# Eight more of each tile's sixty-four key page transfers issued by ScalarE

## The chip, the core and the metric

The kernel runs on one core of one Trainium2 chip. The metric is device time of one execution in microseconds (us); lower is better. The engines are TensorE (PE, matrix products), VectorE (DVE), ScalarE (ACT), GpSimd (POOL) and SyncE (SP); here SP does nothing but wait for semaphores, read page numbers into registers and issue transfers (DMAs). Each engine runs its own instructions in their written order, and engines meet only at semaphores.

## The reference

Two layers with residuals over x of 64 sequences x 32 tokens x 512 channels. The first is attention with a paged cache, and it takes nearly all the time:

```python
q, k, v = (einsum(x, W) for W in (Wq, Wk, Wv))     # 32 query heads, 8 key/value heads, D = 128
q, k = rope(rmsnorm(q)), rope(rmsnorm(k))
k_all = concat([k_cache[block_table], k])          # 16 pages of 32 keys, then the 32 new ones
v_all = concat([v_cache[block_table], v])
probs = softmax(where(valid, q @ k_all.T * SCALE, -1e30))
x = x + (probs @ v_all) @ Wo.T
x = x + layer1(x)                                  # small: two products, a gelu, masks
```

`block_table` names, for each sequence, 16 of 64 pages. All sums are in float32 accuracy: most operands are split into a rounded high part and the remainder (names in H and L), and products take three matrix products.

## The kernel before

The work is cut into 4 passes p (two key/value heads and eight query heads each) by 16 tiles t (four sequences, b = 0 to 3), 64 tiles T in all. A tile has eight slots u, one for each sequence and key/value head: u = 2b and u = 2b + 1 read the keys of sequence b. The tile function of each engine is written out by hand; `pairs` loops over two tiles at a time (an even and an odd one), and writes tiles 0, 1, 14 and 15 of a pass out apart, since new weights come in there: at tile 15 the projection's (`wh` on ACT, `wl` on DVE), at tile 1 the output product's (`woh`, `wol`).

**A slot.** PE does the scores of slot u (L1112 into pS), turns the probabilities of u - 1 (L1183), does a share of the next tile's projections or of the last tile's output product, and multiplies the probabilities of u - 2 with the values (L1202 into pO). DVE masks the scores (L839, `masked`), finishes the copy of pO (`otl`) and scales the probabilities (`norm`). ACT copies pO of slot u - 3 (`oth`, L636 OTH), takes the exponentials of u (`exp`, L652), copies the turned probabilities of u - 1 (`pt`, L636 PTS), and in some slots copies a projection (`projected`), a turned query (`qth`) or an input. POOL fetches value rows by indirect DMA, and applies the rotation.

**The key pages.** The keys of a pass lie in HBM in `kd`, already split in H and L, 64 KB a page. Buffer KK holds the 4 x 16 pages of one tile; there is no second one. The pages of sequence b can come for tile T + 1 as soon as PE's scores of slot 2b + 1 of tile T are done (semaphore `t_s`), and must be there at slot 2b of tile T + 1 (semaphore `d_k[b]`). Each page is one DMA (`load_k`, L283 to L291): L286 reads page numbers from buffer PAGE into registers, and for each page L290 works out the address and issues. The batches before the change:

- b = 0 and b = 2 of the next tile: SP, in that order, late in the tile (L470, L473, L479);
- b = 3 of this tile: SP, early in the tile (L428), since its buffer is freed by the last slot of the tile before;
- b = 1 of the next tile: ACT, four pages in each of slots 3 to 6 (L736 to L745), after `pt` of the slot.

**SP's order in a tile.** Rotation table (L328) and input (L277; it waits until DVE's `xl` at the end of the tile before has read the last one), batch 3, then in an even tile a chunk of raw keys for the next pass into KIN (L436; passes 0 to 2 only; ACT's `kh` reads it in slot 4 of the same tile, and DVE's `kl` after that), in an odd one the store of that chunk (L307). Then `acc_out` writes the running sum of two tiles ago to HBM (L340), waits until it has landed (L343), and `acc_in` reads the next (L335). Then batch 0, batch 2. In tile 1 of a pass L332 (`more_wo`) loads three pieces of output weights between these, in tile 15 L281 loads the projection weights.

Of the kernel before, what the change touches and what calls it, by code (L numbers as in the profile page):

```python
# [14 lines left out]
PAGES, PSIZE, NPP = 64, 32, 16  # L15
# [16 lines left out]
UN = 2 * BT  # L32
# [24 lines left out]
def cond_resid_kernel(nc, x, xT, wqkv, wo, norm_w, kT, vc, pages, table, lens, lens_b, sess_c, sess_b, chan, seq,  # L57
                      w_sess, b_sess, w2, b2, cst, out):
    ctx = ExitStack()
    with ctx:  # L60
# [3 lines left out]
        def sem(name):  # L64
            return ctx.enter_context(nc.semaphore(name))
# [100 lines left out]
        t_s, t_pt, t_pv, t_qkv, t_op, t_qt = (sem("t_" + n) for n in ("s", "pt", "pv", "qkv", "op", "qt"))  # L166
# [7 lines left out]
        v_step, g_step, s_step, a_step = (sem(n) for n in ("v_step", "g_step", "s_step", "a_step"))  # L174
# [29 lines left out]
        def known(t):  # L204

            return t if isinstance(t, int) else -1

        def done(T, u):

            return T * UN + (u + 1)  # L210
# [36 lines left out]
        def pieces(p, k):  # L247

            return p * PIECES + (k + 1)
# [26 lines left out]
        def load_x(e, t):  # L276
            e.dma_start(XR[:, :, :], xT[bass.ds(t, 1)].rearrange("a p c n -> p (a c) n")).then_inc(d_xr, 16)  # L277

        def load_w(e, p, k):
            src = piece(wqkv[bass.ds(p, 1)].rearrange("a p c n -> p (a c) n"), k)  # L280
            e.dma_start(AREAS[AREA[k]], src).then_inc(d_w[AREA[k]], 16)  # L281

        def load_k(e, p, t, b, lo, hi):  # L283

            row = bass.at_runtime_partition(PAGE[0:1, lo:hi], t * BT + b)
            _, ids = nc.values_load_multi_w_load_instructions(  # L286
                row, engines=(e.engine,), min_val=0, max_val=PAGES - 1,
                skip_runtime_bounds_check_because="the DMA itself checks its address against kd")
            for i, page in enumerate(ids):
                e.dma_start(KK[:, b, lo + i, :, :, :].rearrange("p h l k -> p (h l k)").bitcast(F32),  # L290
                            kd[bass.ds(p * PAGES + page, 1)].rearrange("a d n -> d (a n)")).then_inc(d_k[b], 16)  # L291
# [20 lines left out]
        def _(sp):  # L312
# [14 lines left out]
            def load_tab(t):  # L327
                sp.dma_start(TAB[:, :, :], tabd[bass.ds(t, 1)].rearrange("a p (c d) -> p (a c) d", d=D)).then_inc(d_tab, 16)  # L328
# [70 lines left out]
            def keys(p, T, t, b, lo=0, hi=NPP):  # L399


                if known(T) != 0:
                    sp.wait_ge(t_s, done(T - 1, 2 * b + 1))
                    sp.sem_inc(s_step, 1)
                load_k(sp, p, t, b, lo, hi)

            def tile(p, T, t, par, ahead, nxt, c):
                if ahead == 0 and nxt:

                    sp.wait_ge(t_qt, T * 3 + 3)  # L410

                    sp.sem_inc(s_step, 1)
                if ahead or nxt:

                    sp.wait_ge(g_rope, T * 3 + 3)
                    load_tab(t + 1 if ahead else 0)
                    if ahead == 0:
                        for k in (2, 3):
                            load_w(sp, p + 1, k)
                        sp.wait_ge(v_wl, pieces(p + 1, 0))  # L420
                        load_w(sp, p + 1, 4)
                    if ahead >= 2 or nxt:

                        sp.wait_ge(v_xl, T + 2)
                        load_x(sp, t + 2 if ahead >= 2 else 1 - ahead)
                if ahead == 1 and nxt:
                    load_w(sp, p + 1, 0)
                keys(p, T, t, 3)  # L428
                if c is not None and par == 0:


                    if known(T) == 0:
                        sp.wait_ge(g_kl, AHEAD)
                    else:
                        sp.wait_ge(v_kl, c - AHEAD)
                    sp.dma_start(KIN[:, :], kT[bass.ds(c, 1)].rearrange("a d n -> d (a n)")).then_inc(d_kin[AHEAD - 1], 16)  # L436
                if c is not None and par == 1:

                    sp.wait_ge(v_kl, c - (AHEAD - 1))
                    store_k(sp, c, KOUT[:, :, :, :, :])  # L440
                if known(T) == 1:

                    sp.wait_ge(d_x0, 16)
                elif known(T) != 0:
                    if known(t) in (0, 1):
                        acc_out(p - 1, T - 2, t + NT - 2)
                    else:
                        acc_out(p, T - 2, t - 2)
                if known(T) != 0:
                    if known(t) == 0:  # L450
                        acc_in(p - 1, NT - 1)
                    else:
                        acc_in(p, t - 1)

                def more_wo(n):

                    sp.wait_ge(v_wol, p * QH + 2 * n)
                    load_wo(p, n)

                if known(t) == 1:  # L460
                    more_wo(1)
                if ahead == 0 and nxt:
                    sp.wait_ge(v_wl, pieces(p + 1, 1))
                    load_w(sp, p + 1, 5)


                    sp.wait_ge(d_kd, (p * CHUNKS + 2 * CHUNKS) * 16)
                if ahead or nxt:
                    p1, t1 = (p, t + 1) if ahead else (p + 1, 0)
                    keys(p1, T + 1, t1, 0, 0, NPP // 2)  # L470
                    if known(t) == 1:
                        more_wo(2)
                    keys(p1, T + 1, t1, 0, NPP // 2, NPP)  # L473
                    if known(t) == 1:
                        more_wo(3)
                    if ahead == 0:
                        sp.wait_ge(v_wl, pieces(p + 1, 4))
                        load_wo(p + 1, 0)
                    keys(p1, T + 1, t1, 2)  # L479
                if ahead == 1 and nxt:  # L480

                    sp.wait_ge(g_rope, T * 3 + 6)

                    sp.sem_inc(s_step, 1)
                    load_w(sp, p + 1, 1)
                if ahead == 0 and not nxt:
                    l1_parameters()

                    sp.wait_ge(t_pv, done(T, 3) + CRED)
                    for k in range(4):  # L490
                        l1_tile(k, k)
                    acc_out(p, T - 1, t - 1)
                    acc_in(p, t)
# [140 lines left out]
        def _(act):  # L634
            def copy(dst, src, **kw):
                return nc.scalar.activation(dst, src, ACT.Copy, **kw)  # L636
# [7 lines left out]
            def pt(T, u):  # L644

                act.wait_ge(t_pt, done(T, u))
                copy(PTS[:, u % 2, :, :].rearrange("p k n -> p (k n)"), pPT[:, :]).then_inc(a_pt, 1)
# [78 lines left out]
            def tile(p, T, t, par, ahead, nxt, c):  # L726
                first = known(T) == 0
                for u in range(UN):
                    if not (first and u < 3):
                        oth(T, u - 3, par)  # L730
                    exp(T, u)
                    if u == 0 and not first:
                        qth(T, 2, par)
                    if not (first and u < 1):
                        pt(T, u - 1)
                    if 3 <= u < 7 and (ahead or nxt):  # L736
                        if u == 3 and not ahead:

                            act.wait_ge(d_kd, (p * CHUNKS + 2 * CHUNKS) * 16)
                        if u == 3:  # L740

                            act.wait_ge(t_s, done(T, 3))
                            act.sem_inc(a_step, 1)
                        p1, t1 = (p, t + 1) if ahead else (p + 1, 0)
                        load_k(act, p1, t1, 1, (u - 3) * 4, (u - 2) * 4)  # L745
                    if not ahead and nxt:
                        for k in PIECES_OF[u]:
                            wh(p + 1, k)
                    if u == 4 and par == 0 and c is not None:
                        kh(c)  # L750
                    if known(t) == 1:
                        if u == 0:

                            act.wait_ge(t_op, T)
                        for h in HEADS[u]:
                            woh(p, h)
                    if ahead or nxt:
                        for j in thirds("end", u, ahead):
                            projected(T + 1, j, 1 - par, p=None if ahead else p + 1)
                        for j in thirds("turn", u, ahead):  # L760
                            qth(T + 1, j, 1 - par)
                        if u == 7 and (ahead >= 2 or nxt):
                            xh(T + 2)
# [603 lines left out]
```

## Time and profile before

| | us |
|---|---|
| median of 3 runs | 2676.39 (2675.63 to 2681.27) |
| profiled execution, its own time | 2681.93 |
| its span, first to last instruction | 2679.7 |
| busy in the span: PE / DVE / POOL / ACT | 2379.3 / 1902.8 / 1853.3 / 1132.2 |

The page of the profile gives busy times, and at its end the chain of work that ended last. SP has no busy time in it: issuing and waiting are not counted as busy. What SP does is read from its timeline and from the chain, where its work is named SPq (the q stands for an engine's sequencer, which also issues ACT's DMAs, as ACTq). A tile is taken from DVE's first L839 in its slot 0 to that of the next tile.

### The profile page before, as it was taken

How to read it: one execution, taken by the hardware profiler on the slowest of the kernel's cores; microseconds unless marked ns; L12 is line 12 of the kernel's file. 1: busy time of each engine (PE TensorE's matmuls, PEld its weight loads, DVE VectorE, ACT ScalarE, POOL GpSimd, SP SyncE). 2: the span in 40 equal slices, each digit the busy share in tenths (PEclk: the TensorE clock that was granted, in tenths of full speed). 3: DMA queues.
4: the chain of work that ended last, by engine and by line, in shares of the span. 5: the costliest groups of instructions: out<-in, count | busy, mean ns of one | idle time of the engine just before them, and what ended most of it. 6: DMA issues, size and time to landing. Idle time of an engine off the chain costs nothing.

```text
span 2679.7 us, 64693 instructions
## 1 busy us (share of the span) xinstructions
PE 2379.3 (89%) x15361; PEld 2113.0 (79%) x15361; DVE 1902.8 (71%) x5856; ACT 1132.2 (42%) x2707; POOL 1853.3 (69%) x2078
## 2 busy tenths in 40 slices
PE   2789999999779999999887999999978999999998
PEld 1678888888768888888676888888867888988883
DVE  7677777677666777777665777677766787777766
ACT  3344444444434444444443444444444444444435
POOL 6567777678557777777574877677755788777770
PEclk7899999999989999999998999999999999999999
DMA  8867767667666667777765676666766666666663
GB/s 259 258 194 202 208 199 204 201 196 219 207 195 185 203 199 203 203 206 206 236 182 175 197 210 205 198 198 198 220 211 199 194 198 197 201 194 192 200 172 114
DMA packets 735236, 538.43 MB, mean 201 GB/s; under 512 B 90800, under 2 KB 650304, under 8 KB 734912
## 3 DMA queue, kind: packets, MB, share of 16 engines
q1 hardware_dynamic: 537600, 330.21, 41.8%
q0 software_dynamic: 49696, 134.83, 17.5%
q10 hardware_dynamic: 147680, 70.84, 9.3%
q14 instruction: 208, 1.70, 0.2%
q8 instruction: 52, 0.85, 0.1%
HBM read 492.53 MB, written 47.19 MB: 201 GB/s over the span
## 4 chain that ended last, share of the span: by engine, by line
SPq 47%; issue 19%; PE 12%; DMA 10%; DVE 7%; ACTq 2%; ACT 2%; POOL 1%; DVEq 0%; POOLq 0%
SPq L290 37%; DMA accd<-ACC 8%; SPq L286 6%; PE pF L1112 4%; PE pO L1202 3%; PE pS L1112 2%; ACTq L290 1%; DVE PB L839 1%; SPq L335 1%; SPq L277 1%; PE pPT L1183 1%; DVE QU L873 1%; DMA STAGE<-in_wo 1%; SPq L328 1%; PE pO L1203 1%
## 5 line engine op out<-in xcount | busy, mean ns | idle before, releaser
L533 POOL DMA_INDIRECT VV<-in_vc,IDXC x1024 | 1043.9, 1019 | 411.4 <-issue 347.3
L652 ACT ACTIVATE PB<-PB,BIAS 128x544 f32<-128x544 f32 x512 | 384.3, 751 | 813.8 <-DVE BIAS L839 805.5
L1202 PEld LDWEIGHTS pO<-PTS,VV 128*128 128x128 f32 x4096 | 543.0, 198 | 195.5 <-DVE OTL L822 163.6
L1202 PE MATMUL pO<-PTS,VV 128*128 128x128 f32 x4096 | 573.6, 285 | 136.1 <-DVE OTL L822 134.6
L839 DVE CUSTOM_DVE_ANT_0 PB<-pS,MASK 128x544 f32<-128x544 f32 x512 | 369.4, 722 | 324.6 <-PE pS L1112 316.8
L1112 PE MATMUL pS<-KK,QTH 128*128 128x288 f32 (+1 forms) x2048 | 470.1, 319 | 48.3 <-DMA KK<-kd 35.3
L1112 PE MATMUL pF<-WH,XH 128*128 128x512 f32 x768 | 319.9, 416 | 65.4 <-DVE WL L822 40.9
L1112 PEld LDWEIGHTS pS<-KK,QTH 128*128 128x128 f32 x2048 | 333.0, 197 | 55.4 <-issue 55.1
L1183 PE MATMUL pPT<-IDENT,PB 128*128 128x128 f32 x2048 | 317.4, 279 | 4.1 <-DVE PB L854 2.1
L554 POOL TENSOR_TENSOR RSTD<-RV,EXPO 128x4 f32<-128x4 f32 (+1 forms) x192 | 187.9, 979 | 190.9 <-DVE RV L877 189.2
L1112 PE MATMUL pF<-WH,XL 128*128 128x512 f32 x768 | 316.5, 412 | 0.0
L854 DVE TENSOR_SCALAR PB<-PB,RS 128x544 f32<-128x544 f32 x512 | 300.6, 587 | 18.0
L1112 PE MATMUL pF<-WL,XH 128*128 128x512 f32 x768 | 311.2, 405 | 0.0
L1112 PE MATMUL pS<-KK,QTL 128*128 128x288 f32 (+1 forms) x1024 | 303.3, 296 | 0.0
L566 POOL TENSOR_TENSOR QU<-QU,TAB 128x512 f32<-128x512 f32 (+1 forms) x192 | 226.3, 1179 | 103.9 <-DVE QU L883 98.2
L636 ACT ACTIVATE PTS<-pPT 128x512 f32<-128x512 f32 x512 | 296.2, 579 | 0.3 <-PE pPN L1184 0.3
L1183 PEld LDWEIGHTS pPT<-IDENT,PB 128*128 128x128 f32 x2048 | 242.9, 143 | 9.2 <-DVE PB L854 5.2
L1112 PE MATMUL pF<-WOH,OTH 128*128 128x512 f32 x512 | 215.5, 421 | 10.1 <-DVE WOL L822 9.4
L636 ACT ACTIVATE OTH<-pO 128x128 fp32r<-128x128 f32 x512 | 140.0, 273 | 199.6 <-PE pO L1203 194.6
L1112 PEld LDWEIGHTS pF<-WH,XH 128*128 128x128 f32 x768 | 148.4, 193 | 92.5 <-DVE WL L822 26.2
L1112 PE MATMUL pF<-WOL,OTH 128*128 128x512 f32 x512 | 208.8, 408 | 0.0
L1203 PE MATMUL pO<-PN,VN 128*128 128x128 f32 x1024 | 204.7, 283 | 0.0
(104 smaller groups left out, 3975.7 us busy)
## 6 DMA issues: line engine op xcount, KB each, us to landing
KK<-kd SPq DMA_DIRECT2D x3088, 64.0 KB
KK<-kd ACTq DMA_DIRECT2D x1008, 64.0 KB
VV<-in_vc,IDXC POOLq DMA_INDIRECT x1024
ACC<-accd SPq DMA_DIRECT2D x64, 256.0 KB, 2.8
accd<-ACC SPq DMA_DIRECT2D x64, 256.0 KB
XR<-in_xT SPq DMA_DIRECT2D x63, 256.0 KB
TAB<-tabd SPq DMA_DIRECT2D x63, 256.0 KB
kd<-KOUT SPq DMA_DIRECT2D x26, 512.0 KB
```

The source lines that it names most:

```text
L290: e.dma_start(KK[:, b, lo + i, :, :, :].rearrange("p h l k -> p (h l k)").bitcast(F32), kd[bass.ds(p * PAGES + page, 1)].rearrange("a d n ...
L533: nc.gpsimd.indirect_dma_start(out=VV[:, b, blk, :], out_offset=None, in_=vc, in_offset=bass.IndirectOffsetOnAxis(ap=IDXC[:, par, n:n + 1] ...
L554: nc.gpsimd.tensor_tensor(RSTD[:, h0:h0 + n], RV[:, h0:h0 + n], EXPO[:, 0:n], ALU.pow).then_inc(g_rstd, 1)
L566: nc.gpsimd.tensor_tensor(u, by_head(QN[:, cols], n), c, ALU.mult).then_inc(g_u, 1)
L636: return nc.scalar.activation(dst, src, ACT.Copy, **kw)
L652: nc.scalar.activation(PB[:, u % 2, :], PB[:, u % 2, :], ACT.Exp, bias=BIAS[:, u:u + 1], scale=-1.0, accum_out=RSUM[:, u:u + 1]).then_inc( ...
L839: nc.vector.tensor_tensor_reduce(out=PB[:, u % 2, :], in0=pSC, in1=MASK[:, u // 2 % 2, :], scale=-SCALE, scalar=3e38, op0=ALU.add, op1=ALU ...
L854: nc.vector.tensor_scalar(PB[:, u % 2, :], PB[:, u % 2, :], RS[:, u:u + 1], None, ALU.mult).then_inc(v_norm, 1)
L1112: last = mm(dst, a, b, start=(i == 0), stop=(i == total - 1))
L1183: turn(pPT[:, k * P:(k + 1) * P], PB[:, u % 2, k * P:(k + 1) * P], IDENT[:, :])
L1202: mm(pO[:, 0:P], VV[:, b, k, hk * D:(hk + 1) * D], PTS[:, u % 2, k, :], start=(k == 0), stop=False)
L1203: mm(pO[:, 0:P], VN[:, par, hk * D:(hk + 1) * D], PN[:, u, :], start=False, stop=True).then_inc(t_pv, 1)
```

## The change

For batch 3, SP issues pages 0 to 7 only. Pages 8 to 11 are issued by ACT in slot 0 of the same tile, pages 12 to 15 in slot 1, in both after `pt`. In slot 0 ACT first waits until the scores of the tile before are done (`t_s` at T x 8), which `exp` of that slot implies already. Nothing else moves. A tile's pages are then 40 on SP and 24 on ACT.

```diff
@@ SP, tile()
                 if ahead == 1 and nxt:
                     load_w(sp, p + 1, 0)
-                keys(p, T, t, 3)
+                keys(p, T, t, 3, 0, NPP // 2)
                 if c is not None and par == 0:
@@ ACT, tile()
                     if not (first and u < 1):
                         pt(T, u - 1)
+                    if u < 2:
+                        if u == 0 and not first:
+
+                            act.wait_ge(t_s, T * UN)
+                            act.sem_inc(a_step, 1)
+                        load_k(act, p, t, 3, 8 + u * 4, 12 + u * 4)
                     if 3 <= u < 7 and (ahead or nxt):
```

On SP, in tile 0, this is how the end of batch 3 stands against the kernel before (a TENSOR_LOAD reads page numbers, an ISA row works out an address):

```order
 L290 DMA KK<-kd 128x128
-L290 ISA
-L290 DMA KK<-kd 128x128
...
 L436 DMA KIN<-in_kT 128x512
 L286 TENSOR_LOAD PAGE
```

Eight issues are gone from between the first half of batch 3 and the key chunk.

On ACT, in tile 1 of a pass, slots 0 and 1, against the kernel before (QTH is `qth`, PTS is `pt`, WOH the output weights, OTH is `oth`):

```order
 L636 ACTIVATE PTS<-pPT 128x512
+L286 TENSOR_LOAD PAGE
+L290 ISA
+L290 DMA KK<-kd 128x128
...
 L636 ACTIVATE WOH<-STAGE 128x512 x2
 L636 ACTIVATE OTH<-pO 128x4x32
 L652 ACTIVATE PB,RSUM<-PB,BIAS 128x544
 L636 ACTIVATE PTS<-pPT 128x512
+L286 TENSOR_LOAD PAGE
...
 L636 ACTIVATE QU<-pF 128x256
 L636 ACTIVATE VN<-pF 128x256
```

Four issues stand ahead of the weight copies and of `oth` of the next slot, and four ahead of the projection's copy QU and VN.

## Rows read from the trace of the kernel before

**Rows 1.** The page: the chain that ended last, by engine.

```profile
SPq 47%; issue 19%; PE 12%; DMA 10%; DVE 7%; ACTq 2%; ACT 2%; POOL 1%; DVEq 0%; POOLq 0%
```

**Rows 2.** SP's timeline, two tiles; columns: start us, us, what, merged count.

```profile
1003.32 0.33 SPq L328 DMA_DIRECT2D TAB<-tabd  x1
...
1044.35 0.33 SPq L328 DMA_DIRECT2D TAB<-tabd  x1
...
1046.82 8.34 SPq L290 DMA_DIRECT2D KK<-kd  x16
1055.57 0.33 SPq L436 DMA_DIRECT2D KIN<-in_kT  x1
...
1062.11 18.56 SPq L290 DMA_DIRECT2D KK<-kd  x32
1080.86 0.33 SPq L328 DMA_DIRECT2D TAB<-tabd  x1
```

**Rows 3.** SP's waits: waiter, line, who ended them: total us, times, longest.

```profile
SPq L345 <- DMA accd<-ACC: 223.9, 64, 5.8
...
SPq L404 <- PE pS L1112: 0.3, 1, 0.3
```

**Rows 4.** Windows: stretch, length, busy by engine, clock, DMA share, GB/s; sum is of four.

```profile
167.70:659.70 492.00, 461.87 (x3097) 418.73 (x3095) 360.75 (x1139) 213.37 (x527) 369.19 (x417) 0.98 0.71 204
...
2095.00:2571.80 476.80, 458.83 (x3095) 416.08 (x3093) 362.41 (x1131) 209.62 (x519) 365.83 (x417) 0.99 0.69 199
sum 1953.40, PE 1846.41 PEld 1673.76 DVE 1444.50 ACT 850.04 POOL 1467.44; mean PE 461.60 PEld 418.44 DVE 361.13 ACT 212.51 POOL 366.86
1494.70:1529.80 35.10, 34.78 (x240) 31.52 (x239) 27.82 (x88) 16.12 (x40) 28.22 (x33) 1.00 0.74 211
1529.80:1566.50 36.70, 35.21 (x238) 31.36 (x237) 27.74 (x89) 16.63 (x41) 28.59 (x33) 1.00 0.70 201
1302.80:1360.10 57.30, 43.07 (x241) 37.59 (x238) 33.67 (x94) 22.00 (x46) 28.52 (x32) 0.85 0.70 213
1398.90:1456.40 57.50, 40.79 (x239) 36.02 (x237) 31.48 (x96) 20.25 (x48) 31.87 (x35) 0.81 0.62 181
```

**Rows 5.** The compute engines' waits for transfers, same columns as Rows 3.

```profile
ACT KOUT L636 <- DMA KIN<-in_kT: 75.3, 19, 5.6
...
ACT WOH L636 <- DMA STAGE<-in_wo: 42.6, 4, 12.4
...
PE pS L1112 <- DMA KK<-kd: 35.3, 28, 3.6
```

**Rows 6.** The chain within two tiles: start us, us, what.

```profile
1004.52 1.03 SPq L286
...
1021.13 0.53 SPq L286
...
1041.05 2.92 issue
```

**Rows 7.** Line L290, all issues; nanoseconds: shortest, median, longest.

```profile
L290 SPq DMA_DIRECT2D KK<-kd x3088: 332/333/4923, 42.4 to 2587.8; - x193
...
L290 ACTq DMA_DIRECT2D KK<-kd x1008: 338/344/1977, 91.4 to 2566.8; - x168
```

**Rows 8.** ACT's timeline, slots 1 to 3 of a tile; idle before in brackets.

```profile
1004.16 0.75 ACT L652 ACTIVATE PB<-PB,BIAS 128x544 f32<-128x544 f32 x1 [1.44 <-DVE BIAS L839]
...
1006.71 0.39 ACT L636 ACTIVATE VN<-pF 128x256 f32<-128x256 f32 x1 [0.95 <-PE pO L1203]
...
1008.49 0.75 ACT L652 ACTIVATE PB<-PB,BIAS 128x544 f32<-128x544 f32 x1 [1.22 <-DVE BIAS L839]
...
1012.70 0.75 ACT L652 ACTIVATE PB<-PB,BIAS 128x544 f32<-128x544 f32 x1 [1.44 <-DVE BIAS L839]
...
1013.89 1.37 ACTq L290 DMA_DIRECT2D KK<-kd  x3
1015.38 0.28 ACT L636 ACTIVATE OTH<-pO 128x128 fp32r<-128x128 f32 x1 [1.35 <-PE pO L1203]
```

## The prediction, made before the run

> **What bounds the kernel now.** I read the chain first. Nearly half of it is SP's sequencer (47%), a tenth is transfers, and PE has 12% [rows 1]. On the page PE looks like the bound, busy for 89% of the span; the chain says that it is mostly waiting its turn behind SP, in small pieces. The next view, SP's timeline, shows why: from the table load at 1003.32 to the second one after it at 1080.86, two tiles and 77.5 us, SP issues without a rest [rows 2]. Its waits confirm it. The wait before a batch, for PE to free the old pages (L404), comes to 0.3 us in the whole run, so SP always comes after PE is done; its large wait is for its own write of the running sum, 223.9 us in 64 tiles or 3.5 us a tile [rows 3]. An engine that never finds its start condition unmet is late all the time, and sets the pace.
>
> What SP's lateness costs is seen in the windows. I call tiles 2 to 14 of a pass ordinary; four such stretches hold 52 tiles and take 1953.4 us, 37.6 us a tile [rows 4]. An odd tile in which SP's transfers were in time took 35.1 us, with PE busy for 34.8 of it at full clock: that is PE's own length. An even tile with its raw-key chunk nearly in time took 36.7 (PE 35.2), since ACT's `kh` and DVE's `kl` add work in slot 4 [rows 4]. The difference between these and 37.6 shows up as three waits for transfers: ACT for KIN (75.3 us, 19 times), PE for KK (35.3 us, 28 times) and ACT for output weights (42.6 us in 4) [rows 5]. KIN stands behind batch 3 in SP's queue.
>
> **SP's side of the change.** An issue costs SP more than its own 0.333 us [rows 7], since the address arithmetic stands before it: 16 issues take 8.34 us from the first's start to the last's end, so the pitch is (8.34 - 0.33) / 15 = 0.53 us [rows 2]. Eight fewer save 8 x 0.53 = 4.3 us. The register load of 16 page numbers, 1.03 us, becomes one of 8, 0.53 [rows 6]: 0.5 us more. Together 4.8 us a tile, all on the path as long as SP sets the pace. Two tiles then take SP 77.5 - 9.6 = 67.9 us (in this the 2.92 us at the loop's end, an issue gap at 1041.05 [rows 6], stays). PE's two tiles need 35.1 + 36.5 = 71.6; I take 36.5 for the even one, a little under 36.7, since SP was still a few us late in it. So SP drops below PE by some 3.7 us in two tiles, and **PE is the next bound**.
>
> What SP then waits for: a slot is 35.1 / 8 = 4.4 us, so slot 5's scores, which free batch 2's buffer, are done some 22 us into a tile; and the input load must wait for the end of the tile before. From one table load to the next an even tile takes SP 36.5 us now and an odd one 41.0, 38.1 without the loop's gap [rows 2, 6]. Less 4.8 each, and less batch 2 and a table load (1.0 + 16 x 0.53 + 0.6 = 10.1), SP gets to batch 2 after 21.6 and 23.2 us. So it starts there at 22 to 23, is through by 33, and the loop's gap makes it 1 us late once in two tiles, which the even tile takes back. Batch 2 is wanted in slot 4 of the next tile, 17 us into it, and KIN, issued some 7 us into its tile, at about 20. Both have 10 us in hand, and KK and KIN waits should all but vanish.
>
> **ACT's side.** ACT gets two blocks of four issues a tile, the same as it already has in slots 3 to 6. In slot 3 a block ends 1013.89 + 1.37 - 1012.70 = 2.56 us after the start of that slot's `exp`, and the next `oth` starts at 1015.38 after 1.35 us of idle that PE's pO ended, not the block [rows 8]: its whole price is hidden, because the sequencer issues while the engine computes what was handed to it. Slot 1 is the tight one, as the projection's copies come after its block. From `exp` at 1004.16 the block would end at 1006.72; VN, which ran at 1006.71 after a wait of 0.95 us, would start up to 0.7 us later with the copy ahead of it, and the next `exp` at 1008.49 has 1.22 us of idle before it [rows 8]. That covers it. Price on ordinary tiles: between 0 and two whole blocks, 5.1 us; I take 0, as the nearest rows are the same four issues in the same place of slot 3. The wait for `t_s` is met before `exp` runs. Should that cover go, `oth` comes late, then DVE's `otl`, then PE's next product into pO.
>
> In tile 1 and tile 15 the blocks stand ahead of the weight copies in slot 0 (and 15: slot 1), for which DVE waits in its order; here I take half a block each, 1.3 us (bounds 0 and 2.56).
>
> **The boundary tiles.** Tile 1 took 57.5 us at a clock of 0.81 [rows 4]; ACT waits there 42.6 / 4 = 10.7 us for output weights [rows 5], whose load is issued after batch 3 and the running sum. It comes 4.8 us earlier by the fewer issues and some 2 us by SP being in time: 10.7 becomes about 4, less 1.3 for the block: 5.5 us saved, four times, 22 us. Tile 15 took 57.3 at 0.85 [rows 4]; its projection weights are issued in the same queue, at the end of tile 14 and behind batch 3. By the same 4.8 us and the lateness in two slots, about 9 us of waits go, less two blocks at 1.3: 6 us, three times, 18 us. The long last slot there is POOL's rotation and stays. Bounds for both: 2 and 12 us a tile (nothing but the hidden blocks' cost returned; all of the waits gone).
>
> **The sum.** Ordinary tiles after: 21 even ones with a chunk at 36.5, 18 odd at 35.1, 13 in the last pass (no chunk there) at 35.2: 766.5 + 631.8 + 457.6 = 1855.9, so 1953.4 - 1855.9 = 97.5 us saved. With 22 and 18: 137.5. The profiled execution's own time is 2681.93, so 2544 after; it stood 5.5 us over the median of the runs, 2676.39, and by that ratio the median becomes 2539. I say **2540**.
>
> **A rule to weigh.** In the even window of 36.7 us the transfers ran at a DMA share of 0.70, in the 35.1 us tile at 0.74 and 211 GB/s [rows 4]: the DMA engines have delivered a tile's bytes in PE's own time. The Trainium skill (DMA: Bandwidth & Descriptors, Issuing engines are not separate DMA queues) says that transfers from any engine run on the same 16 DMA engines, and that issuing from several saves only the sequencer's time to issue, usually small. By that rule alone the time stays at 2676, unless issuing is the limit; the rows make issuing the limit, and the sum stands.
>
> **The rivals.**
> 1. *SP still sets the pace, by a dearer issue.* If issues of SP and ACT shut each other out, moving one saves SP only the part outside the shared one: 8 x (0.53 - 0.34) + 0.5 = 2.0 us a tile. Two tiles would be 73.5, over PE's 71.6; the ordinary stretches then save 26 x (75.1 - 73.5) = 42 us, the boundary tiles half, 20: about 2615. Any growth of SP's waits for its write (3.5 us now) by more than 3.7 us in two tiles ends here too. Against it: SP's median, 333 ns, is its shortest but for 1 ns, though ACT issues for a quarter of each tile, and ACT's is 344 against 338 [rows 7]. The Trainium skill (Perfetto Trace Analysis, DMA Instruction — HWDGE (DVE, Sync)) describes a descriptor generator shared between sequencers and locked by one at a time; the rows show next to no such wait.
> 2. *The bytes are the limit.* Then nothing is gained, 2670 to 2685. Against it stand the 0.74 and 211 GB/s of the 35.1 us tile.
> 3. *ACT becomes the pace.* If the blocks in slots 0 and 1 hold up `oth` and `exp` whole, 2 x 2.56 x 64 = 328 us, less 137: 2870, slower than before. It decides from 137 / 64 = 2.1 us a tile left uncovered. Against it slot 3 [rows 8]; for it slot 1's thin cover.
> 4. *More is gained:* with the weights in time and PE at full clock in the boundary tiles, 12 us each instead of 5.5 and 6: 2500.
>
> **How the numbers follow.** Forecast 2540, with 2515 to 2570 of its own: 0.60. Rival 1, 2575 to 2660: 0.19. Rival 4, 2475 to 2515: 0.11. Rival 2: 0.05. Rival 3: 0.05. For 8 in 10 I take all of the forecast's, two thirds of rival 1's and most of rival 4's: 2490 to 2615. About 0.2% is what a measurement of this kernel can tell from no change. Faster: 0.60 + 0.19 + 0.11 = 0.90; within 0.2%: 0.05; slower: 0.05.
>
> **What would show it.** Right: SP's wait at L404 grows from nothing to some us a tile; the share of SP in the chain falls and PE's rises; ACT's wait for KIN and PE's for KK fall to a tenth; odd tiles at 35.1, even ones at 36.5; in slot 1 `exp` still waits for DVE. Wrong: SP still at no wait in L404 (rival 1, with L290's median up); `oth` or VN in slots 0 to 2 waiting for ACT's own issues while PE waits for `otl` (rival 3); KK still late with SP in time (rival 2).

## The result and the profile after

| | before | after |
|---|---|---|
| median, runs on one chip | 2678.83 (4 runs) | 2549.89 (4 runs, 2546.22 to 2552.47) |
| profiled execution, its own time | 2681.93 | 2551.73 |
| span | 2679.7 | 2549.8 |

The ratio is 0.9522, with a 95% interval of 0.9502 to 0.9543: 4.8% faster. The forecast was 2540, its range 2490 to 2615. In the changed kernel, lines behind L736 stand 6 further down (L839 is L845, L1112 is L1118, L1202 is L1208, L822 is L828).

The chain that ended last, by engine, of the kernel after (beside [rows 1]):

```profile
PE 47%; DVE 24%; issue 12%; ACTq 7%; ACT 4%; DMA 2%; SPq 2%; POOL 2%; DVEq 1%; POOLq 0%
```

SP's sequencer falls from 47% to 2%, transfers from 10% to 2%, and PE rises from 12% to 47%. ACT's sequencer rises too, from 2% to 7%; it has 6% in experiment 1, where the new issues are missing, so that share is not their price. SP's timeline of two tiles after, columns as in [rows 2]:

```profile
1594.20 0.33 SPq L328 DMA_DIRECT2D TAB<-tabd  x1
...
1596.20 4.17 SPq L290 DMA_DIRECT2D KK<-kd  x8
1600.75 0.33 SPq L436 DMA_DIRECT2D KIN<-in_kT  x1
...
1608.25 18.66 SPq L290 DMA_DIRECT2D KK<-kd  x32
1630.43 0.33 SPq L328 DMA_DIRECT2D TAB<-tabd  x1
...
1644.29 18.68 SPq L290 DMA_DIRECT2D KK<-kd  x32
1665.71 0.33 SPq L328 DMA_DIRECT2D TAB<-tabd  x1
```

Batch 3 takes SP 4.17 us where 16 issues took 8.34. From table load to table load two tiles are 71.5 us (1665.71 - 1594.20), and SP now stops: batches 0 and 2 end at 1626.91, and the next table load comes 3.5 us later. Its waits, after, columns as in [rows 3]:

```profile
SPq L345 <- DMA accd<-ACC: 269.2, 63, 6.1
SPq L328 <- POOL QU L572: 180.6, 59, 10.7
...
SPq L404 <- PE pS L1118: 21.5, 15, 3.9
```

To compare, five waits of the kernel before that [rows 3] and [rows 5] leave out:

```profile
SPq L328 <- POOL QU L572: 53.6, 10, 10.9
...
PE pO L1202 <- DVE OTL L822: 134.6, 63, 11.8
...
ACT QU L636 <- issue: 51.2, 34, 2.2
...
ACT WH L636 <- DMA QU<-in_wqkv: 28.9, 7, 5.7
...
ACT OTH L636 <- issue: 4.2, 3, 2.4
```

SP's new idle time is at the table load, which waits for POOL's rotation: 180.6 us in 59 tiles after 53.6 in 10. The wait for PE in front of a batch (L404) is there too, but small: 21.5 us in 15 tiles.

The compute engines' waits after:

```profile
PE pO L1208 <- DVE OTL L828: 82.2, 82, 6.5
...
ACT QU L636 <- issue: 134.8, 94, 2.9
...
ACT OTH L636 <- issue: 50.5, 30, 2.6
...
ACT WOH L636 <- DMA STAGE<-in_wo: 16.7, 4, 6.6
...
ACT WH L636 <- DMA QU<-in_wqkv: 5.8, 3, 3.0
...
ACT KOUT L636 <- DMA KIN<-in_kT: 2.0, 1, 2.0
```

ACT's wait for KIN falls from 75.3 us to 2.0, that for output weights from 42.6 to 16.7, that for projection weights from 28.9 to 5.8, and PE's for KK (35.3) is gone from the list. What is new is ACT behind its own issues: QU, the projection's copy, 134.8 us after 51.2, and `oth` 50.5 after 4.2. PE's wait for `otl`, which follows `oth`, falls all the same, from 134.6 to 82.2.

Windows after, columns as in [rows 4]: a pass's ordinary tiles and the sum of the four stretches, an odd tile, an even one, a tile 15, a tile 1, then the sum of the four tiles 2 (which the ordinary stretches contain):

```profile
1376.80:1845.00 468.20, 456.63 (x3100) 411.52 (x3099) 360.41 (x1138) 213.56 (x527) 364.56 (x413) 1.00 0.74 215
...
sum 1863.00, PE 1823.04 PEld 1645.44 DVE 1442.75 ACT 850.91 POOL 1462.05; mean PE 455.76 PEld 411.36 DVE 360.69 ACT 212.73 POOL 365.51
1630.90:1666.00 35.10, 34.74 (x241) 31.53 (x240) 27.90 (x88) 16.00 (x40) 28.23 (x33) 1.00 0.76 225
1594.50:1630.90 36.40, 35.20 (x241) 31.57 (x240) 27.74 (x90) 16.80 (x42) 28.63 (x33) 1.00 0.71 210
630.40:681.10 50.70, 39.51 (x238) 33.77 (x236) 35.12 (x95) 22.02 (x46) 29.87 (x34) 0.93 0.75 224
1327.60:1376.80 49.20, 38.26 (x240) 33.49 (x239) 31.55 (x96) 20.27 (x48) 30.39 (x34) 0.92 0.70 204
...
sum 153.10, PE 144.90 PEld 129.95 DVE 108.94 ACT 66.39 POOL 107.16; mean PE 36.22 PEld 32.49 DVE 27.24 ACT 16.60 POOL 26.79
```

The books of the two profiled executions, all tiles cut the same way: ordinary stretches 1953.4 to 1863.0 (90.4 saved); the four tiles 1 from 215.7 to 191.5 (24.2); the three tiles 15 from 168.5 to 152.6 (15.9); the four tiles 0 from 157.8 to 160.2 (2.4 lost); the two ends of the run 2 us saved. Together 130 us, the difference of the spans. Of the ordinary tiles the 18 even ones with a key chunk (tiles 4 to 14 of passes 0 to 2) went from 40.0 to 36.3 us on average, which is 65.7 of the 90.4 us; the 18 odd ones beside them went from 35.7 to 35.2.

### The profile page after: what moved, and what is told of

Its sections match the earlier page's. It is cut to its first block, busy times and chain, and to the rows that moved or that the text cites. A ratio compares the mean times of both kernels' runs of the same rounds, so it can differ in the third digit from the quotient of the medians.

```text
span 2549.8 us, 64980 instructions
## 1 busy us (share of the span) xinstructions
PE 2347.8 (92%) x15361; PEld 2076.4 (81%) x15361; DVE 1901.3 (75%) x5856; ACT 1133.7 (44%) x2707; POOL 1851.8 (73%) x2078
## 3 DMA queue, kind: packets, MB, share of 16 engines
HBM read 492.53 MB, written 47.19 MB: 212 GB/s over the span
## 4 chain that ended last, share of the span: by engine, by line
PE 47%; DVE 24%; issue 12%; ACTq 7%; ACT 4%; DMA 2%; SPq 2%; POOL 2%; DVEq 1%; POOLq 0%
PE pF L1118 18%; PE pO L1208 11%; PE pS L1118 9%; DVE PB L845 6%; ACTq L290 6%; PE pPT L1189 4%; DVE MASK L832 4%; DVE QU L879 4%; PE pO L1209 3%; DVE QU L889 2%; DVE OTL L828 1%; DVE PN L871 1%; SPq L290 1%; PE pQ L1161 1%; DVE PB L860 1%
## 5 line engine op out<-in xcount | busy, mean ns | idle before, releaser
L1208 PEld LDWEIGHTS pO<-PTS,VV 128*128 128x128 f32 x4096 | 528.8, 194 | 148.3 <-DVE OTL L828 119.1
L1208 PE MATMUL pO<-PTS,VV 128*128 128x128 f32 x4096 | 562.1, 281 | 82.7 <-DVE OTL L828 82.2
L845 DVE CUSTOM_DVE_ANT_0 PB<-pS,MASK 128x544 f32<-128x544 f32 x512 | 368.6, 720 | 278.9 <-PE pS L1118 277.0
L1118 PE MATMUL pS<-KK,QTH 128*128 128x288 f32 (+1 forms) x2048 | 463.9, 316 | 13.4 <-POOL KK L547 5.4
L1118 PE MATMUL pF<-WH,XH 128*128 128x512 f32 x768 | 317.3, 413 | 44.7 <-DVE WL L828 20.4
L1118 PEld LDWEIGHTS pS<-KK,QTH 128*128 128x128 f32 x2048 | 328.1, 194 | 15.2 <-issue 14.9
L1118 PE MATMUL pF<-WH,XL 128*128 128x512 f32 x768 | 314.5, 410 | 0.0
L1118 PE MATMUL pF<-WL,XH 128*128 128x512 f32 x768 | 309.7, 403 | 0.0
L1118 PE MATMUL pS<-KK,QTL 128*128 128x288 f32 (+1 forms) x1024 | 300.4, 293 | 0.0
L1189 PEld LDWEIGHTS pPT<-IDENT,PB 128*128 128x128 f32 x2048 | 237.6, 141 | 25.3 <-issue 15.8
L1118 PE MATMUL pF<-WOH,OTH 128*128 128x512 f32 x512 | 213.9, 418 | 9.5 <-DVE WOL L828 8.8
L1118 PE MATMUL pF<-WOL,OTH 128*128 128x512 f32 x512 | 207.6, 405 | 0.0
L1118 PEld LDWEIGHTS pF<-WH,XH 128*128 128x128 f32 x768 | 147.1, 191 | 70.8 <-issue 17.6
L1118 PE MATMUL pF<-WOH,OTL 128*128 128x512 f32 x512 | 203.6, 398 | 0.0
```

The costliest lines, as they stand in the source:

```text
L845: nc.vector.tensor_tensor_reduce(out=PB[:, u % 2, :], in0=pSC, in1=MASK[:, u // 2 % 2, :], scale=-SCALE, scalar=3e38, op0=ALU.add, op1=ALU ...
L1118: last = mm(dst, a, b, start=(i == 0), stop=(i == total - 1))
L1189: turn(pPT[:, k * P:(k + 1) * P], PB[:, u % 2, k * P:(k + 1) * P], IDENT[:, :])
L1208: mm(pO[:, 0:P], VV[:, b, k, hk * D:(hk + 1) * D], PTS[:, u % 2, k, :], start=(k == 0), stop=False)
```

## The experiments

Theory: SP's issuing set the pace, and ACT issues at almost no cost until PE is the bound. Rivals: ACT's issues are dear; SP's lateness came from what stands in front of one urgent transfer; each issue taken off SP is worth the same, wherever it goes.

**1. Eight pages off SP and none on ACT.**

```diff
@@ SP, tile(), kernel before
-                keys(p, T, t, 3)
+                keys(p, T, t, 3, 0, NPP if known(T) == 0 else NPP // 2)
```

> The eight pages are left out: SP issues pages 0 to 7 of batch 3, ACT none of the other eight (from tile 1 on; those pages keep old keys). SP's side of the change alone, without ACT's price. Theory (ACT's blocks are hidden on ordinary tiles, and cost about 1.3 us each where they stand ahead of weight copies): 2530 to 2548, at most 15 us under the changed kernel's 2550, all of it in tiles 1 and 15 of a pass; ordinary tiles stay at 35.1 and 36.3. Rival (ACT's blocks cost something everywhere): 2500 or less. Rival (the bytes matter): also 2500 or less, since 6% of the bytes are gone, with ordinary tiles under 35.1.

Measured: 2543.2, ratio 0.9495 (0.9469 to 0.9522). Sums of the windows: ordinary stretches, then the three tiles 15:

```profile
sum 1861.20, PE 1821.51 PEld 1644.83 DVE 1445.44 ACT 848.28 POOL 1462.85; mean PE 455.38 PEld 411.21 DVE 361.36 ACT 212.07 POOL 365.71
...
sum 144.80, PE 115.19 PEld 98.57 DVE 104.64 ACT 65.34 POOL 88.27; mean PE 38.40 PEld 32.86 DVE 34.88 ACT 21.78 POOL 29.42
```

This kernel computes with old keys in these eight pages from the second tile on, and PE's wait for the batch counts them out. With eight of a tile's page transfers not made at all the time is only 7 us under the changed kernel's. The ordinary tiles are the same to 1.8 us in 52; tile 15 is 2.6 us shorter each, (152.6 - 144.8) / 3, and the tiles 1 are the same (191.1 in sum). So the whole gain comes from what SP no longer does, and ACT's part is dear in tile 15 alone. Nor do the bytes set the ordinary tiles' time: 459.50 MB are read here and 492.53 in the changed kernel, with the same result.

**2. ACT's block alone, with whole pages.** The kernel before, SP unchanged, and ACT copies eight pages a tile to spare rows of HBM, at the change's place.

```diff
@@ ACT, tile(), kernel before
+                    if u < 2:
...
+                        load_spare(act, p, t, 3, 8 + u * 4, 12 + u * 4)
```

> The kernel before, with all 48 issues on SP, and ACT issues eight more transfers of the same size in slots 0 and 1, to a spare place in HBM. ACT's price alone, with SP as it was. Theory (SP sets the pace, ACT's blocks are hidden): 2665 to 2700, SP's median issue still 333 ns. Rival (issues of SP and ACT shut each other out): SP's issues longer, 8 x 0.34 = 2.7 us a tile more, 2780 to 2850. Rival (the bytes are the limit): over 2720, in proportion to 6% more bytes read and the writes.

Measured: 2724.98, ratio 1.0169 (1.0133 to 1.0204): 45 us slower: more than the theory allowed, and in the range that was given for the bytes. ACT's wait for KIN and PE's for KK (75.3 and 35.3 before, [rows 5]):

```profile
ACT KOUT L648 <- DMA KIN<-in_kT: 85.5, 19, 6.5
```
```profile
PE pS L1130 <- DMA KK<-kd: 48.5, 30, 4.6
```

The transfers that PE and ACT already waited for come later still, and the ordinary stretches take 1992.0, 38.6 more. This kernel moves 526.08 MB in and 80.74 MB out of HBM, before 492.53 and 47.19. So the run did not isolate issuing; experiment 5 repeats it with hardly any bytes.

**3. The key chunk ahead of batch 3.** Nothing moves to ACT; the KIN load changes places with batch 3 in SP's queue.

```diff
@@ SP, tile(), kernel before
-                keys(p, T, t, 3)
                 if c is not None and par == 0:
...
                     sp.dma_start(KIN[:, :], kT[bass.ds(c, 1)].rearrange("a d n -> d (a n)")).then_inc(d_kin[AHEAD - 1], 16)
+                keys(p, T, t, 3)
```

> The kernel before, except that SP issues the raw-key chunk (KIN) ahead of batch 3 instead of behind it; as many issues as before. Theory (SP's number of issues is the pace): the wait for KIN goes, but SP stays late and PE waits for KK instead, once the slack of the other deadlines is used up: 2610 to 2660. Rival (only the place of KIN behind batch 3 mattered): 2550 to 2590, most of the gain.

Measured: 2658.02, ratio 0.9926 (0.9905 to 0.9948). The wait for KIN is gone, and PE's for key pages has grown from 35.3:

```profile
PE pS L1112 <- DMA KK<-kd: 62.0, 37, 3.9
```

SP holds 52% of the chain here. The 75.3 us at KIN [rows 5] were a symptom: with SP late, what stands further back in its queue becomes late instead, and about a sixth of the gain comes.

**4. Half the dose.** ACT issues four pages, in slot 0; SP keeps twelve of batch 3 (44 and 20 a tile).

```diff
@@ SP, changed kernel
-                keys(p, T, t, 3, 0, NPP // 2)
+                keys(p, T, t, 3, 0, 12)
@@ ACT, changed kernel
-                    if u < 2:
+                    if u < 1:
...
-                        load_k(act, p, t, 3, 8 + u * 4, 12 + u * 4)
+                        load_k(act, p, t, 3, 12, 16)
```

> Half of the change: ACT issues four pages in slot 0 only, SP 44, ACT 20. Theory (a threshold: SP needs to be at or under PE's pace): two tiles of SP are about 72.5 us against PE's 71.5, and the slack of the deadlines takes the rest over the 13 ordinary tiles of a pass: these at 35.1 and 36.3 to 36.8 nearly throughout, tiles 1 and 15 about 2 us longer than in the changed kernel: 2555 to 2580. Rival (linear in the number of issues): half of the gain, 2610 to 2620.

Measured: 2560.35, ratio 0.9563 (0.9536 to 0.9591): more than nine tenths of the gain from half of the change. The ordinary stretches:

```profile
sum 1865.10, PE 1820.56 PEld 1643.77 DVE 1446.07 ACT 849.93 POOL 1462.84; mean PE 455.14 PEld 410.94 DVE 361.52 ACT 212.48 POOL 365.71
```

They are as short as with the whole dose; SP already waits 135.0 us at the table load. What the second four pages bring is in tile 1: the four take 200.6 here, 191.5 after. The linear rival falls.

**5. ACT's block alone, with hardly any bytes.** As experiment 2, but each of the eight transfers brings 64 B for each of 128 partitions into a spare buffer.

```diff
@@ load_spare, against experiment 2
-                e.dma_start(spare[lo + i - 8],
-                            kd[bass.ds(p * PAGES + page, 1)].rearrange("a d n -> d (a n)")).then_inc(d_spare, 16)
+                e.dma_start(SPARE[:, lo + i - 8, :],
+                            kd[bass.ds(p * PAGES + page, 1), :, 0:16].rearrange("a d n -> d (a n)")).then_inc(d_spare, 16)
```

> As the run with ACT's block alone (the kernel before, all 48 issues on SP, and eight more issues by ACT in slots 0 and 1), but each extra transfer is 64 B for each of 128 partitions, into a spare place in SBUF: as many descriptors, an eighth of the bytes, no writes to HBM. That run took 45 us more than before, and SP's issues over 400 ns rose in number. Theory (it was the bytes and the HBM writes that held SP's queue up, not the issuing): 2675 to 2695, SP's long issues back to the count of before. Rival (issuing from ACT holds SP up): 2715 to 2730 again.

Measured: 2683.72, ratio 1.0028 (1.0012 to 1.0045). SP's issues of key pages (shortest, median, longest in ns):

```profile
L301 SPq DMA_DIRECT2D KK<-kd x3088: 332/333/4825, 41.0 to 2593.6; - x193
```

512 more issues by ACT leave SP's median where it was [rows 7]. Issuing, with these few bytes, costs 0.3%, so what cost experiment 2 the rest was its pages; whether by their reading or their writing, the runs don't tell. Much of it shows in the tail of SP's own issues: over 400 ns were 68 of the 3088 before, 273 in experiment 2 and 90 here, and in experiment 2 they took 34 us more in sum (1105.6 after 1071.2). Nor are there as many packets as in experiment 2, as was expected: a transfer here is 144 packets on ACT's queue, as a key page is, and one of experiment 2 only 32.

**6. Half as much again.** ACT issues twelve pages, in slots 0 to 2; SP 36 and ACT 28 a tile.

```diff
@@ SP, changed kernel
-                keys(p, T, t, 3, 0, NPP // 2)
+                keys(p, T, t, 3, 0, 4)
@@ ACT, changed kernel
-                    if u < 2:
+                    if u < 3:
...
-                        load_k(act, p, t, 3, 8 + u * 4, 12 + u * 4)
+                        load_k(act, p, t, 3, 4 + u * 4, 8 + u * 4)
```

> The change taken further: ACT issues twelve pages of batch 3, in slots 0, 1 and 2; SP 36, ACT 28. Theory (threshold passed, PE is the bound): ordinary tiles stay at 35.1 and 36.3; in tiles 1 and 15 SP comes 2 us earlier and a third block stands ahead of weight copies, so these roughly cancel: 2540 to 2560. Rival (linear): 2485 to 2495. Rival (a third block is one too many for ACT): ordinary tiles over 36, 2570 or more.

Measured: 2544.91, ratio 0.9519 (0.9503 to 0.9535), the changed kernel's. The ordinary stretches and the three tiles 15:

```profile
sum 1858.30, PE 1821.46 PEld 1644.31 DVE 1443.72 ACT 842.88 POOL 1463.74; mean PE 455.36 PEld 411.08 DVE 360.93 ACT 210.72 POOL 365.94
...
sum 157.90, PE 122.19 PEld 104.63 DVE 104.17 ACT 66.04 POOL 91.31; mean PE 40.73 PEld 34.88 DVE 34.72 ACT 22.01 POOL 30.44
```

SP has still more time (79.1 us of waits at L404) and nobody uses it; 5.3 us come back in tile 15: its slot 2, where the third block stands, takes 7.2 us, in the changed kernel 5.3.

**7 and 8. What now paces the tiles.** Two edits of the changed kernel: in tile 1 the second piece of output weights is loaded ahead of the running sum's write (7); the late copies of the key chunk, `kh` on ACT and `kl` on DVE, move from slot 4 to slot 7 (8).

```diff
@@ SP, tile(), experiment 7
+                if known(t) == 1:
+                    sp.wait_ge(v_wol, p * QH + 2)
+                    load_wo(p, 1)
...
-                if known(t) == 1:
-                    more_wo(1)
@@ ACT and DVE, tile(), experiment 8
-                    if u == 4 and par == 0 and c is not None:
+                    if u == 7 and par == 0 and c is not None:
```

> The changed kernel, with SP's second load of output weights in tile 1 put ahead of the write of the running sum (and the wait for it) instead of behind it. Theory (what is left of tile 1's loss is that load's place in SP's queue): it comes some 5 us earlier, ACT's wait for it, 16.7 us in four, goes to about 0, tile 1 some 4 us shorter, four times: 2530 to 2538. Rival (the later weight loads or POOL are as late): no change, 2545 to 2555.

Measured: 2533.58, ratio 0.9489 (0.9471 to 0.9506). The four tiles 1:

```profile
sum 180.60, PE 149.15 PEld 130.74 DVE 125.74 ACT 80.40 POOL 121.89; mean PE 37.29 PEld 32.69 DVE 31.43 ACT 20.10 POOL 30.47
```

> The changed kernel, with the split of the raw-key chunk (ACT's kh, DVE's kl) in slot 7 of the even tile instead of slot 4, where there is a block of four issues and a long stretch of DVE. Theory (what sets even tiles apart from odd ones, 36.3 against 35.15, is this work's place in slot 4): even tiles come to 35.2 to 35.5, 24 tiles by about 1 us: 2522 to 2535. Rival (DVE or ACT has no room anywhere, the cost moves along): even tiles at 36.3 again, 2545 to 2555.

Measured: 2532.97, ratio 0.9477 (0.9459 to 0.9494). The ordinary stretches:

```profile
sum 1848.10, PE 1818.21 PEld 1646.03 DVE 1470.78 ACT 850.36 POOL 1466.14; mean PE 454.55 PEld 411.51 DVE 367.69 ACT 212.59 POOL 366.54
```

Tile 1 gives 10.9 us in the one (191.5 to 180.6), the ordinary tiles 14.9 in the other (1863.0 to 1848.1): the order of the weights and the copies in slot 4 are two of the things that bound the changed kernel. ACT's wait for output weights did not go to about 0 in 7, as was expected, but from 16.7 us in four waits to 13.1 in seven: the second piece comes earlier, and a later one is waited for. In 8 the even tile fell only from 36.4 to 35.9, not to the 35.2 expected: slot 4 became 2.1 us shorter and slot 7 1.3 longer.

**9 and 10. Both edits, and ACT's block behind the weight copies.** Experiment 9 is 7 and 8 together. Experiment 10 moves ACT's issues, in 9, behind its copies `wh` and `woh`:

```diff
@@ ACT, tile(), experiment 10 against 9
-                    if u < 2:
...
-                        load_k(act, p, t, 3, 8 + u * 4, 12 + u * 4)
...
+                    if u < 2:
...
+                        load_k(act, p, t, 3, 8 + u * 4, 12 + u * 4)
                     if ahead or nxt:
```

> The changed kernel with both of the last two edits: the second chunk of output weights asked for ahead of the running sum's write, and the late copies of the key chunk moved from slot 4 to slot 7. If the two waits are separate stretches of the path (one in tile 1 of each pass, one in every even tile), the two gains of 16 and 17 us add up: 2514 to 2522 us. If the later key copies bring back in tile 1 what the earlier weights saved, 2528 to 2536, as each alone.

Measured: 2523.62, ratio 0.9404 (0.9381 to 0.9426), the fastest but for the next, and faster than both kernels of this case. The median came out between the two cases. By their medians 7 and 8 gain 16 and 17 us over the changed kernel, 9 gains 26; by their ratios it is 9, 12 and 32. The changed kernel, these two and 9 were timed on three occasions, with the kernel before at 2678.83, 2673.32 and 2684.05, so whether the gains add up whole stays open. In the profiled execution of 9 both are there: the tiles 1 take 181.3 us, the ordinary ones 1850.4.

> As the run with both edits, with ScalarE's eight issues of a tile moved behind its copies of the output weights (ahead of the projection) instead of in front of them. If what the issues still cost is in tile 1 and tile 15, where the weight copies wait behind them (about 1.3 us in each of four tiles 1 and 2.4 us in each of three tiles 15), 4 to 12 us below the run with both edits. If the projection's other work on ScalarE is then late by as much, the same time within 3 us.

Measured: 2521.75, ratio 0.9393 (0.937 to 0.9415), the same as 9. The tiles 15 take 151.7 (152.3 in 9) and the tiles 1 184.4 (181.3). But the same sum hides a shift. DVE's two copies `wl` in slots 0 and 1 of a tile 15, in the changed kernel and then here, with the idle time before them in brackets:

```profile
635.28 1.23 DVE L828 TENSOR_TENSOR WL<-STAGE,WH 128x1024 fp32r<-128x1024 f32 x1 [1.34 <-ACT WH L636]
...
640.67 1.23 DVE L828 TENSOR_TENSOR WL<-QU,WH 128x1024 fp32r<-128x1024 f32 x1 [1.91 <-ACT WH L636]
```
```profile
1229.87 1.21 DVE L830 TENSOR_TENSOR WL<-STAGE,WH 128x1024 fp32r<-128x1024 f32 x1
...
1234.49 1.23 DVE L830 TENSOR_TENSOR WL<-QU,WH 128x1024 fp32r<-128x1024 f32 x1 [0.73 <-ACT WH L638]
```

With the block in front DVE waits for `wh`, which stands behind the issues; with the block behind, as without any block (0 and 0.72 us in experiment 1), hardly. These two slots are 1.9 us a tile shorter here than in 9. One of the three tiles gives 4.1 us back in slots 4 and 5, where ACT waits 4.0 us for a projection weight that SP issued 2.4 us later than in 9; whether the block's new place causes that, one tile does not tell. So the order does cost what experiment 1 found in tile 15, and moving the block did not gain it.

**11. The block ahead of `exp`.** The changed kernel, with ACT's issues of slots 0 and 1 in front of that slot's exponential (but in tile 0).

```diff
@@ ACT, tile(), changed kernel
+                    if u < 2 and not first:
...
+                        load_k(act, p, t, 3, 8 + u * 4, 12 + u * 4)
                     exp(T, u)
...
-                    if u < 2:
+                    if u < 2 and first:
```

> The changed kernel with ScalarE's issues of slots 0 and 1 ahead of the exponential in these slots instead of behind it. If the issues cost nothing only because ScalarE has its idle time behind the exponential, the 2.56 us now stand in front of work that the loop waits for, and the exponential's own wait of about 1.3 us covers only half: 1 to 2.5 us more in a tile, 2600 to 2700 us. If any place in the slot hides them, 2547 to 2558 us.

Measured: 2614.39, ratio 0.9737 (0.9709 to 0.9765): nearly half of the gain is gone. An even tile and the odd one after it, and ACT in the even one's slot 0:

```profile
862.40:901.10 38.70, 35.45 (x240) 31.66 (x239) 27.65 (x90) 16.78 (x42) 28.19 (x33) 1.00 0.67 197
901.10:936.80 35.70, 34.99 (x241) 31.67 (x240) 28.01 (x89) 16.07 (x40) 28.09 (x33) 1.00 0.76 221
```
```profile
863.26 2.16 ACTq L290 DMA_DIRECT2D KK<-kd  x4
865.54 0.75 ACT L652 ACTIVATE PB<-PB,BIAS 128x544 f32<-128x544 f32 x1 [2.75 <-issue]
```

The same eight issues cost 65 us over the ordinary tiles (1928.4 after 1863.0) when `exp` waits for them: the price is in the place, not in the instructions.

**12. Experiment 1 with ACT's eight small transfers.** The edits of 1 and 5 together: no second half of batch 3, ACT's issues without their bytes.

> The kernel without any second half of batch 3 after the first tile (as in the first experiment, so the output is computed from old keys there), with ScalarE issuing eight transfers of 64 B by 128 partitions in their place. If ScalarE's issues are what the block costs in tile 15 (144.8 us for three tiles 15 without them, 152.6 in the changed kernel), the three are back at 151 to 154 us and the median is 2547 to 2553. If it is the bytes of the pages, which meet the weights' transfers there, the three stay at 144 to 147 us and the median at 2541 to 2546. SyncE's wait for its running sum's write (216.8 us without the pages, 269.2 with them) stays near 217 if bytes lengthen it.

Measured: 2544.69, ratio 0.95 (0.9479 to 0.9521). Tiles 15 take 50.0, 50.3 and 50.5: 150.8 in sum, after 144.8 without the issues and 152.6 with the pages. So of the 7.8 us there about 6 are issuing and the rest is left for the bytes. The median lies in the range that was given for the bytes, and the tiles 15 just under that for the issues; the two cases are too close for the median to tell them apart. SP's wait for its write:

```profile
SPq L356 <- DMA accd<-ACC: 232.7, 64, 5.8
```

It is 216.8 us in experiment 1 and 269.2 after, so some 16 of these 52 us come with the issues and their few bytes, the rest with the pages.

## Why the prediction held, point by point

- **SP sets the pace, PE is next:** right. The chain changed hands (47% to 2%, PE 12% to 47%), and experiments 1, 4 and 6 show a threshold: four, eight or twelve pages on ACT, or eight pages nowhere, all give ordinary stretches of 1858 to 1865 us.
- **4.8 us a tile off SP:** right by the timeline (8.34 to 4.17 for the issues), with issue medians as before: 332/333 ns on SP and 338/344 on ACT, though ACT now issues 1520.

```profile
L290 SPq DMA_DIRECT2D KK<-kd x2576: 332/333/4684, 41.9 to 2445.4; - x199
...
L290 ACTq DMA_DIRECT2D KK<-kd x1520: 338/344/2195, 77.7 to 2451.4; - x190
```

  Rival 1 falls with these rows: the mean issue grew from 347 to 351 ns on SP and from 359 to 375 on ACT, and SP's wait for its write by 45.3 / 32 = 1.4 us in two tiles, where the rival named 3.7. The Trainium skill (Perfetto Trace Analysis, DMA Instruction — HWDGE (DVE, Sync)) describes a generator that sequencers share and lock for exclusive use; no cost of such a lock shows in these medians.
- **SP's spare time in two tiles, 3.7 us:** mis-sized. The step took the pair of 77.5 us [rows 2] for typical; the mean pair was 1953.4 / 26 = 75.1 [rows 4], with which rival 1 reckons. 75.1 - 9.6 = 65.5, 6.1 under PE's 71.6. SP's waits grew by 127.0 at L328, 45.3 at L345 and 21.2 at L404, 193.5 us; 185 of them fell in the ordinary stretches, 7.1 a pair. It is also why half the dose did: by 77.5 - 4.8 = 72.7 SP would still have been the later one, by 70.3 it is not.
- **Where SP waits:** wrong in the place. "SP's wait at L404 grows from nothing to some us a tile" came out as 21.5 us in 64 tiles. The step named two gates, `t_s` and the input load, and left out the table load in front of both, which waits for POOL: 2.8 us a tile. No term of the sum goes by which gate it is.
- **ACT's blocks hidden on ordinary tiles, price 0:** right; 0.03 us a tile by experiment 1. But the cover is thinner than slot 3 let expect. ACT's timeline after, slots 0 to 2 of an even tile, then `exp` of slot 2 in the odd one, and last `exp` of slot 2 in an odd tile of experiment 6:

```profile
1597.66 1.68 ACTq L290 DMA_DIRECT2D KK<-kd  x3
1599.45 0.28 ACT L636 ACTIVATE OTH<-pO 128x128 fp32r<-128x128 f32 x1 [2.38 <-issue]
...
1600.66 1.37 ACTq L290 DMA_DIRECT2D KK<-kd  x3
1602.17 0.39 ACT L636 ACTIVATE QU<-pF 128x256 f32<-128x256 f32 x1 [1.23 <-issue]
...
1603.94 0.75 ACT L652 ACTIVATE PB<-PB,BIAS 128x544 f32<-128x544 f32 x1 [0.94 <-DVE BIAS L845]
...
1640.31 0.75 ACT L652 ACTIVATE PB<-PB,BIAS 128x544 f32<-128x544 f32 x1 [0.25 <-DVE BIAS L845]
```
```profile
1493.60 0.76 ACT L652 ACTIVATE PB<-PB,BIAS 128x544 f32<-128x544 f32 x1
```

  `oth` and QU do wait for the issues, and `exp` behind slot 1's block keeps 0.94 or 0.25 us of its 1.22 [rows 8]. In tile 3 of two passes it keeps nothing and comes 0.4 and 0.6 us late, and these tiles take 35.4 us. In experiment 6 nothing is left in most odd tiles, `exp` is up to 0.2 us late, and they still take 35.0 to 35.2: a little lateness there costs nothing. The sign "in slot 1 `exp` still waits for DVE" held in the odd tile shown (1.44 us) and not in the even one, where `exp` of slot 1 follows `oth` at once. Experiment 11 shows what an uncovered block costs.
- **Even tile 36.5, odd 35.1:** right (36.4 and 35.1). **Ordinary stretches 1855.9:** 7.1 short. The step that failed is calling tile 2 ordinary: the four took 153.1 where three at 36.5 and one at 35.2 make 144.7, 8.4 us more. The kernel before has part of this, so 4.7 of the 8.4 could have been read there:

```profile
sum 149.40, PE 143.75 PEld 128.81 DVE 110.36 ACT 66.22 POOL 105.95; mean PE 35.94 PEld 32.20 DVE 27.59 ACT 16.55 POOL 26.49
```

  That tile 1 leaves it behind is likely and not shown; with tile 1's weights earlier (experiment 7) the four take 148.7.
- **Boundary tiles, 22 and 18 us:** measured 24.2 and 15.9. ACT's wait for output weights is 16.7 / 4 = 4.2, as worked out (about 4). The half block was right for tile 15 (2.6 us for two by experiment 1), and for the reason given: in its slots 0 and 1 DVE waits 1.34 + 1.91 us for `wh` behind the issues, 0.72 without them. ACT's waits for projection weights in the three tiles 15 fell from 25.9 to 2.7 us, 7.7 a tile where about 9 was said, and 7.7 less 2.5 is 5.2, where 5.3 were measured. For tile 1 half a block was too much (0.1 us by experiment 1), though experiment 12, with issues and no pages, has 194.8 for the four.
- **The sum, 137.5:** 130 in the profiled executions. The tiles 2 (8.4) make up the difference; the other misses, tiles 0 among them, cancel to within 1 us, which is luck. By the medians the saving is 128.9 and the time 10 us above the 2540.
- **Rivals 2, 3 and 4:** rival 2, the bytes, falls with experiment 1. Of rival 3's sign half came: `oth` and QU wait for ACT's own issues, but PE waits less for `otl` than before. Rival 4's 12 us a boundary tile were about 6 and 5.
- **The rule that was weighed:** the Trainium skill (DMA: Bandwidth & Descriptors, Issuing engines are not separate DMA queues) calls the sequencer's time saved usually small beside the transfer. The same 492.53 MB came from HBM in both kernels and the rate rose from 201 to 212 GB/s. Here the measurement decides: the sequencer's time was worth 4.8%. That transfers of all issuers interleave on the same engines agrees with SP waiting longer for its write when ACT's pages fly (269.2 us after 216.8 without them).

## What to carry to other kernels

An engine that only issues has no busy time, so look for the wait that never occurs: where a queue never finds its start condition unmet, it is late, and any transfer behind it shows up as somebody's wait. Moving one urgent transfer forward in such a queue moves the wait (experiment 3); moving issues to an engine with idle time behind its urgent instruction ends it, and only until the next bound (half the dose gave nine tenths). Issues that stand ahead of a copy for which another engine waits are not free (tile 15). Take the pace from the mean of a stretch, not from one pair of tiles, and count the first tile after a boundary with the boundary.

## What had not been expected of the hardware

- Pages in flight lengthen an unrelated transfer: SP waits 269.2 / 63 = 4.3 us for its 256 KB write of the running sum with ACT's pages of slot 1 beside it, 3.4 without (216.8 / 64; 217.2 / 63 with only slot 0's four pages). With 8 KB transfers in the pages' place it is 232.7 / 64 = 3.6.
- Copying eight pages a tile from HBM to HBM cost 38.6 us of ordinary tiles, though the kernel's own transfers were the same, and SP's issues took 34 us more in sum; eight transfers of 8 KB in their place cost 7.5 us in all by the ratio (0.28% of 2673.32).
